# A vision tower on one core: a pipeline one step shorter, with every engine's order of work rearranged

## The diff under test

Two constants move: the half steps from the last exponents of an image to its attention output (7 to 6), and the steps from a tile's projection to the end (9 to 8); a rounding term in `projection_steps` goes from -1 to 0. The call lists of all five engine loops are put into another order with other offsets. No instruction is added to a tile or taken from it. On TensorE, seen against the same scores, `transpose_xn` stands ahead of `project_out`, `transpose_xr` and one `transpose_max` stand around the embedding, `transpose_yr` belongs to a tile one step further back, and `ffn_out` stands at the end of the step. In the diff the SyncE (DMA) loop, which is reordered in the same way, is left out.

```diff
@@ -80,7 +80,7 @@
         turn.append(top[-1])
         for g in range(GROUPS):
             soft.append(max(soft[-1] + 1 if soft else 0, turn[-1] + 2))
-        out.append(soft[-1] + 7)
+        out.append(soft[-1] + 6)
     return top, turn, soft, out
 
 
@@ -91,12 +91,12 @@
 def projection_steps():
     steps = []
     for i in range(TILES):
-        steps.append(max(steps[-1] + 1 if steps else 0, (OUT_AT[final_image(i)] + -1) // 2))
+        steps.append(max(steps[-1] + 1 if steps else 0, (OUT_AT[final_image(i)] + 0) // 2))
     return steps
 
 
 PROJ_AT = projection_steps()
-STEPS = PROJ_AT[-1] + 9
+STEPS = PROJ_AT[-1] + 8
 
 
 def tile_at(s):
...
@@ -701,46 +701,46 @@
             pe.wait_ge(setup_pool, SETUP_POOL)
             pe.wait_ge(setup_dve, 1)
             for s in range(-1, STEPS):
+                for i in tile_at(s - 3):
+                    project_qk(i)
+                for n in at(MAX_AT, 2 * s):
+                    max_scores(n)
+                for i in at(PROJ_AT, s - 2):
+                    ffn_in(i)
+                for n in at(EXP_AT, 2 * s - 2):
+                    weigh_values(n)
+                if s == 2:
+                    turn_tables()
                 for n in at(EXP_AT, 2 * s - 1):
                     weigh_values(n)
                 for n in at(EXP_AT, 2 * s):
                     exp_scores(n)
+                for i in tile_at(s - 2):
+                    transpose_xn(i)
+                if s == SUM_STEP + 1:
+                    weight_sums()
                 for i in at(PROJ_AT, s):
                     project_out(i)
-                if s == SUM_STEP + 1:
-                    weight_sums()
                 for i in tile_at(s - 3):
                     project_v(i)
-                for i in at(PROJ_AT, s - 1):
-                    transpose_xr(i)
                 for n in at(MAX_AT, 2 * s + 1):
                     max_scores(n)
-                if s == 2:
-                    turn_tables()
-                for i in at(PROJ_AT, s - 7):
-                    ffn_out(i)
-                for i in tile_at(s - 2):
-                    transpose_xn(i)
+                for i in at(PROJ_AT, s - 6):
+                    transpose_yr(i)
+                for b in at(NMAX_AT, 2 * s):
+                    transpose_max(b)
                 for i in tile_at(s):
                     embed(i)
                 if s >= TILES + LATE:
                     keep_busy(s)
-                for i in at(PROJ_AT, s - 5):
-                    transpose_yr(i)
+                for i in at(PROJ_AT, s - 1):
+                    transpose_xr(i)
+                for b in at(NMAX_AT, 2 * s + 1):
+                    transpose_max(b)
                 for n in at(EXP_AT, 2 * s + 1):
                     exp_scores(n)
-                for b in at(NMAX_AT, 2 * s):
-                    transpose_max(b)
-                for b in at(NMAX_AT, 2 * s + 1):
-                    transpose_max(b)
-                for i in tile_at(s - 2):
-                    project_qk(i)
-                for n in at(MAX_AT, 2 * s + 2):
-                    max_scores(n)
-                for i in at(PROJ_AT, s - 1):
-                    ffn_in(i)
-                for n in at(EXP_AT, 2 * s):
-                    weigh_values(n)
+                for i in at(PROJ_AT, s - 6):
+                    ffn_out(i)
 
         @block.scalar
         def _(act):
@@ -874,42 +874,42 @@
             act.wait_ge(setup_pool, SETUP_POOL)
             permute_weights()
             for s in range(-1, STEPS):
-                for i in at(PROJ_AT, s - 3):
-                    tanh_gate(i)
-                for n in at(EXP_AT, 2 * s - 4):
+                for n in at(EXP_AT, 2 * s - 3):
                     copy_o(n)
                 for i in at(PROJ_AT, s - 2):
-                    round_x(i)
+                    even_x(i)
+                for n in at(EXP_AT, 2 * s - 2):
+                    exps(n)
+                for i in tile_at(s - 3):
+                    copy_xT(i)
+                for i in at(PROJ_AT, s - 4):
+                    sum_squares(i)
+                for i in tile_at(s - 4):
+                    copy_v(i)
+                for i in at(PROJ_AT, s - 6):
+                    even_y(i)
+                for b in at(NMAX_AT, 2 * s - 2):
+                    copy_maxT(b)
+                for i in at(PROJ_AT, s - 7):
+                    copy_yiT(i)
+                for i in at(PROJ_AT, s - 5):
+                    round_y(i)
+                for i in at(PROJ_AT, s - 2):
+                    copy_xiT(i)
+                for b in at(NMAX_AT, 2 * s - 1):
+                    copy_maxT(b)
+                for n in at(EXP_AT, 2 * s - 1):
+                    exps(n)
                 if s == 2:
                     copy_tables()
-                for i in at(PROJ_AT, s - 2):
-                    even_x(i)
-                for n in at(EXP_AT, 2 * s - 3):
-                    copy_o(n)
-                for n in at(EXP_AT, 2 * s - 2):
-                    exps(n)
-                for i in tile_at(s - 4):
-                    copy_v(i)
-                for i in at(PROJ_AT, s - 5):
-                    even_y(i)
-                for i in at(PROJ_AT, s - 2):
-                    copy_xiT(i)
-                for i in tile_at(s - 3):
-                    copy_xT(i)
-                for i in at(PROJ_AT, s - 3):
-                    sum_squares(i)
-                for i in at(PROJ_AT, s - 4):
-                    round_y(i)
-                for i in at(PROJ_AT, s - 6):
-                    copy_yiT(i)
-                for n in at(EXP_AT, 2 * s - 1):
-                    exps(n)
-                for b in at(NMAX_AT, 2 * s - 1):
-                    copy_maxT(b)
-                for b in at(NMAX_AT, 2 * s - 2):
-                    copy_maxT(b)
                 for i in tile_at(s - 3):
                     copy_qk(i)
+                for i in at(PROJ_AT, s - 2):
+                    tanh_gate(i)
+                for n in at(EXP_AT, 2 * s - 2):
+                    copy_o(n)
+                for i in at(PROJ_AT, s - 1):
+                    round_x(i)
 
         @block.vector
         def _(dve):
@@ -1057,46 +1057,46 @@
             dve.memset(qkT[:, 0:GROUPS, :], 0.0).then_inc(qkT_cleared, 1)
             dve.memset(qkT[:, GROUPS:2 * GROUPS, :], 1.0).then_inc(qkT_cleared, 1)
             for s in range(-1, STEPS):
-                if s == SUM_STEP + 3:
-                    round_wout()
-                for b in at(OUT_AT, 2 * s + 2):
-                    invert(b)
-                for i in at(PROJ_AT, s - 1):
-                    stats(i, h2_ready, st2, mv2, stats2)
-                for n in at(MAX_AT, 2 * s - 1):
-                    row_max(n)
-                for i in at(PROJ_AT, s - 8):
-                    finish(i)
-                if s == SUM_STEP:
-                    sum_weights()
-                for b in at(OUT_AT, 2 * s + 3):
-                    invert(b)
-                for i in at(PROJ_AT, s - 1):
-                    gain_x(i)
                 for b in at(OUT_AT, 2 * s):
                     normalise(b)
-                for i in at(PROJ_AT, s - 3):
-                    max_y(i)
-                for b in at(OUT_AT, 2 * s + 1):
+                for b in at(OUT_AT, 2 * s - 1):
                     normalise(b)
-                for i in tile_at(s - 1):
-                    add_bias(i)
-                if s == SUM_STEP + 2:
-                    round_win()
-                for i in at(PROJ_AT, s - 1):
-                    quant_x(i)
                 for n in at(MAX_AT, 2 * s):
                     row_max(n)
                 for i in at(PROJ_AT, s - 2):
                     gated(i)
-                for i in at(PROJ_AT, s - 3):
+                for i in at(PROJ_AT, s - 4):
                     quant_y(i)
                 for i in tile_at(s - 1):
                     stats(i, h_ready, st1, mv1, stats1)
+                if s == SUM_STEP:
+                    sum_weights()
                 for i in at(PROJ_AT, s):
                     residual(i)
+                if s == SUM_STEP + 2:
+                    round_win()
+                for b in at(OUT_AT, 2 * s + 4):
+                    invert(b)
+                for i in at(PROJ_AT, s):
+                    stats(i, h2_ready, st2, mv2, stats2)
+                for n in at(MAX_AT, 2 * s + 1):
+                    row_max(n)
                 if s == SUM_STEP + 1:
                     scale_weights()
+                for i in at(PROJ_AT, s):
+                    gain_x(i)
+                for i in tile_at(s):
+                    add_bias(i)
+                for i in at(PROJ_AT, s - 3):
+                    max_y(i)
+                for i in at(PROJ_AT, s):
+                    quant_x(i)
+                if s == SUM_STEP + 3:
+                    round_wout()
+                for i in at(PROJ_AT, s - 6):
+                    finish(i)
+                for b in at(OUT_AT, 2 * s + 3):
+                    invert(b)
 
```

(58 more changed lines are left out.)

## What the kernel has to compute

```python
patches = patchify(images)                              # (64, 196, 768)
hidden = jnp.einsum('npd,hd->nph', patches, W_lin) + b_lin
h = concat([cls_tok, cls_token, hidden])                # (64, 198, 192)
# attention, 12 heads of 16, on layernorm(h)
qkv = x @ w_qkv.T
q = _rope(q * scale); k = _rope(k)
attn = softmax(einsum('bhid,bhjd->bhij', q, k))
h = h + (einsum('bhij,bhjd->bhid', attn, v) -> heads joined) @ w_proj.T + b_proj
# feed-forward, on layernorm(h)
bitlinear(x, w, g): x_norm = x * rsqrt(mean(x*x) + 1e-6) * g
                    x_q = round(x_norm * 127/max|x_norm|) * max|x_norm|/127   # per token
                    w_q = clip(round(w / mean|w|), -1, 1) * mean|w|
                    return x_q @ w_q.T
up, gate = split(bitlinear(x, w_in, g_in))              # 2 x 512
h = h + bitlinear(silu(gate) * up, w_out, g_out)        # 512 -> 192
```

## Baseline

| what | value |
|---|---|
| median of 3 runs (lowest, highest) | 1190.31 us (1190.08, 1194.06) |
| the profiled execution, its own time | 1195.66 us |
| its span | 1193.9 us |
| granted TensorE clock, mean | 0.989 of full speed |
| TensorE (PE) busy | 1135.8 us, 95% |
| ScalarE (ACT) busy | 962.2 us, 81% |
| VectorE (DVE) busy | 957.7 us, 80% |
| GpSimd (POOL) busy | 904.4 us, 76% |
| chain that ended last, share of PE | 83% |
| DMA engines busy, q1 | 39.7% |

### Its profile

One profiled execution on the slowest core, in us unless ns is written; L12 is line 12 of the kernel. 1 busy time (PEld: TensorE's weight loads), 2 busy tenths in 40 slices (PEclk: granted clock), 3 DMA queues, 4 the chain that ended last, 5 costly groups with the idle time before them and its releaser, 6 DMA issues.

```text
span 1193.9 us, 37826 instructions
## 1 busy us (share of the span) xinstructions
PE 1135.8 (95%) x12728; PEld 886.6 (74%) x12728; DVE 957.7 (80%) x2335; ACT 962.2 (81%) x1843; POOL 904.4 (76%) x1613
## 2 busy tenths in 40 slices
PE   6788999999999999999999999999999999999888
PEld 6676777777777777777777777777777777776556
DVE  3555788888888888888888888898888888888785
ACT  2345788888888888888888888888888888888785
POOL 4845898888788888878778878888878888786364
PEclk9889999999999999999999999999999999999999
DMA  8524334443434444444434444444443544322110
GB/s 223 152 61 113 104 100 109 130 114 95 121 100 121 116 120 113 117 112 113 123 86 123 122 110 102 114 113 106 115 122 96 130 115 115 91 76 70 41 45 30
DMA packets 205042, 127.61 MB, mean 107 GB/s; under 512 B 58257, under 2 KB 204246, under 8 KB 204758
## 3 DMA queue, kind: packets, MB, share of 16 engines
q1 hardware_dynamic: 202928, 123.63, 39.7%
q10 hardware_dynamic: 1926, 1.58, 0.5%
HBM read 64.92 MB, written 10.64 MB: 63 GB/s over the span
## 4 chain that ended last, share of the span: by engine, by line
PE 83%; ACT 6%; DVE 4%; issue 3%; DMA 2%; POOL 1%; SPq 1%; POOLq 0%; ACTq 0%; DVEq 0%
PE turn L566 16%; PE score L628 14%; PE turn L650 10%; PE turn L679 7%; PE turn L596 7%; PE score L608 7%; ACT prob L789 5%; PE turn L637 5%; PE turn L658 4%; PE turn L697 3%; PE turn L659 2%; DVE nmax L973 2%; PE turn L548 2%; PE turn L576 2%; PE turn L687 2%
## 5 line engine op out<-in xcount | busy, mean ns | idle before, releaser
L973 DVE TENSOR_REDUCE nmax<-score 99x8 f32<-99x1584 f32 x192 | 347.3, 1809 | 143.3 <-PE score L608 143.1
L789 ACT ACTIVATE prob<-score 99x1584 f32<-99x1584 f32 x192 | 286.5, 1492 | 76.8 <-PE score L628 76.1
L566 PE MATMUL turn<-wlin,xp 128*128 128x192 f32 x1188 | 218.6, 336 | 8.9 <-DMA xp<-in_x 8.5
L566 PEld LDWEIGHTS turn<-wlin,xp 128*128 128x128 f32 x1188 | 198.8, 197 | 10.1 <-issue 9.6
L628 PE MATMUL score<-qkT 32*99 32x198 f32 x3072 | 179.9, 348 | 8.2 <-DVE nmax L973 8.1
L1168 POOL TENSOR_TENSOR yg<-early,gout 128x512 f32<-128x512 f32 x99 | 126.2, 1274 | 41.9 <-DVE early L1033 39.3
L628 PEld LDWEIGHTS score<-qkT 32*99 32x99 f32 x3072 | 116.5, 161 | 51.2 <-issue 42.0
L596 PE MATMUL turn<-xT,wqkv 96*128 96x128 f32 x1188 | 153.6, 279 | 0.0
L650 PE MATMUL turn<-prob,vaug 99*32 99x198 f32 x3072 | 151.3, 337 | 0.0
L596 PEld LDWEIGHTS turn<-xT,wqkv 96*128 96x128 f32 x1188 | 140.5, 192 | 8.5 <-issue 8.5
L650 PEld LDWEIGHTS turn<-prob,vaug 99*32 99x32 f32 x3072 | 90.1, 110 | 63.2 <-issue 39.8
(11 more groups left out here) (98 smaller groups left out, 2286.4 us busy)
## 6 DMA issues: line engine op xcount, KB each, us to landing
xp<-in_x SPq DMA_DIRECT2D x63, 588.0 KB, 5.0
qkT<-qkd SPq DMA_DIRECT2D x168, 96.0 KB, 2.3
orec<-rden_kept SPq DMA_DIRECT2D x192, 49.5 KB
out<-h SPq DMA_DIRECT2D x99, 96.0 KB, 1.9
tab<-joined SPq DMA_DIRECT2D x98, 96.0 KB, 2.5
onum<-osb SPq DMA_DIRECT2D x64, 99.0 KB, 2.5
vaug<-vt SPq DMA_DIRECT2D x30, 148.5 KB
onum<-osb SPq DMA_DIRECT2D x64, 49.5 KB, 2.1
```

The costliest lines, as they stand in the source:

```text
L566: last = pe.matmul(turn[:, k, 0:D], xp[:, c, place:place + TILE], wlin[:, c, :], start=(c == 0), stop=(c == KC - 1))
L789: act.activation(prob[:, :, 4 * g:4 * g + 4, :].rearrange("p t r n -> p r t n"), score[0:TT, :, 0:2 * TOKENS].rearrange("p r (t n) -> p r ...
L973: dve.tensor_reduce(nmax[:, b % 2, :, g:HEADS:GROUPS].rearrange("p t r -> p r t"), score[0:TT, :, 0:2 * TOKENS].rearrange("p r (t n) -> p ...
```

## Measured

Slower: a run takes 1.2% more time than it did.

The kernel after took 1206.88 us in the median (1201.87 to 1208.58) against 1191.21 us for the kernel before on the same chip: 1.0121 times the time, with a 95% interval of 1.0085 to 1.0157. The profiled executions differ by 12.9 us of span, 1206.8 against 1193.9.

What follows compares the result with a forecast made beforehand. The prediction took TensorE to bound the kernel where the change acts; 3 us of score-buffer waits plus 1.3 us at the end, off 1190.3 us, gave about 1186 us, range 1174 to 1199.

Steps and rivals of the forecast that it cites:

- the other engines have 26 to 38 us to spare in 200: Between 400 and 600 us: TensorE busy 197.09 of 200 us; VectorE, ScalarE and GpSimd have 26 to 38 us spare.
- the steady stretch can give back only TensorE's idle time: Steady tiles: no instruction leaves a tile, so only TensorE's idle time can be saved; 3 us taken off.
- 3 of the 5.3 us of waits on the score buffer: TensorE, 200 to 1000 us: of 4.2 us waiting for exponents and 1.1 us for maxima, 3 us go.
- the longer product between the scores: TensorE, odd exponent scores to next maxima scores: second feed-forward product, 0.44 us, replaces two transposes of 0.27 us; 0.17 us more cover.
- one group of idle products at the end: After the last feed-forward product: one of two groups of idle products, 2.63 us together, goes, saving about 1.3 us.
- the rest of the end: Rest of the 44 us at the end: a chain through all engines, its length hardly altered by the new offsets.
- strongest way to the other side: GpSimd's gain on y waits for ScalarE's rounding; 99 tiles wait some 0.2 us more; about 1210 us; slower by over 0.5%: 0.24.

## Looking back

### Why the prediction was wrong

The prediction was 1186 us, with a range from 1174 to 1199 us, and 1206.9 us were measured.

**The main cause.** The loss has two causes, of about one size, both in the rearranged orders and neither in the shorter pipeline. One is on VectorE: the gain on x (`gain_x`) now stands directly behind the 1.81 us score maximum. The two instructions of GpSimd's `norm_factor`, which start during that maximum, grow from 0.745 to 2.182 us for each tile, since GpSimd is shut out until the gain has ended, and GpSimd becomes the engine that sets the pace: it makes up 46% of the chain that ended last, and TensorE 20% instead of 83%. With only the row maximum of yg (`max_y`) moved in between, the kernel took 1196.6 us and the stall was gone. The other is on the DMA queue: the transposed maxima, on which the scores for the exponents wait, are issued behind three copies of inverse denominators that wait for a store. With only the maxima put ahead of these copies the kernel took 1198.6 us. With both moves it took 1182.1 us, 0.65% faster than the kernel before, with the shorter pipeline kept. As ratios to the kernel before:

| | inverse denominators ahead of maxima | behind them |
|---|---|---|
| gain directly behind the score maximum | 1.0121 (the changed kernel) | 1.0067 |
| row maximum of yg in between | 1.0052 | 0.9935 |

From the fastest corner the stall alone costs 1.3% and the late DMA alone 1.2%; together they cost 1.9%, less than their sum. The intervals of 1.0067 (1.005 to 1.0084) and 1.0052 (1.0031 to 1.0073) overlap, so that which is the larger is not shown. The price of the late DMA holds more than waits: in the profiled execution with the row maximum of yg in between, TensorE's granted clock fell to about half behind waits of 1.75 to 2.54 us for it.

**Steps of the prediction, one by one.**

- It said that TensorE bounds the kernel and that the other engines have 26 to 38 us to spare in 200, so that the steady stretch can give back only TensorE's idle time. This is the step that failed. It took the busy times of the engines as given in any order. GpSimd's rose by 106.5 us on the same instructions, because of what VectorE ran beside them, and used up its waits of about 1.1 us a tile (80.6 us over 72 tiles from 200 to 1000 us in before; 8.9 us over 70 tiles in after). So 70 steady tiles took 10.4 us more, where the prediction took 3 us off in all. TensorE's busy time was not given either: with both causes taken out it is 758.3 us for 70 tiles that took 769.6 us before.
- It left the order of the DMA queue out, and nothing in it could have given the second cause.
- It said that 3 of the 5.3 us of waits on the score buffer would go. Those waits did go: 0.9 us are left, in the changed kernel and with both causes taken out. That the longer product between the scores did it was not tested by itself. And it is not what makes the kernel without the two causes 7.5 us faster than the kernel before: there TensorE's waits in all are longer over 70 tiles (13.7 us against 5.6), and what shrank is its busy time, by 0.16 us a tile. The output projection gives 0.07 us of that (34.7 us instead of 39.6 over 70 tiles); where the rest comes from was not isolated.
- It said that one group of idle products at the end would go, for 1.3 us. It did: 1.33 us stand there instead of 2.63. But it said too that the rest of the end would hardly alter, and from the bias of tile 90 to the end the changed kernel takes 225.0 us where before took 220.1. With both causes taken out it is 217.0 us.
- Its strongest way to the other side was 1210 us, by GpSimd's gain on y waiting for ScalarE's rounding and delaying the rounding of q and k. The time and the end of the chain were near: TensorE waits 9.5 us for the rounded q and k from 200 to 1000 us. The cause was another: GpSimd's wait for that rounding is 0.6 us in the whole run. That 1210 us lies near the measured time is luck.

**Who is in conflict with whom.** The held GpSimd instructions end right behind the gain on x, which reads h and gin, both in SBUF. The Trainium skill, page "SBUF — State Buffer", section "Who interferes with whom", states that "A DVE instruction with two SBUF inputs contends with a GpSimd instruction that reads SBUF". The traces agree: with the final residual or the row maximum of yg in its place, one SBUF input each, the second of the two, a power, took 0.55 us. In these traces the hold begins already while the gain waits in its queue: one GpSimd instruction was held from 515.57 to 517.48 us, and the gain itself ran only from 517.01 to 517.42 us. In the changed kernel none of the two instructions of `norm_factor` that started in the first 0.15 us of a maximum with the gain behind it was held, and all that started more than 0.30 us into it were. That it is the second SBUF input that matters, and not something else about the gain, is argued from that section and these counterparts; a gain with one SBUF input was not tried.

### What to carry to other kernels

Reordering an engine's static list changes not only its waits but how long instructions of its neighbour take: read in both engines' timelines which instruction follows a long one, and, as far as this one pair shows, keep a VectorE instruction with two SBUF inputs from standing directly behind a long one while GpSimd has work on the path. A stall like this sets a pace of its own. With it, the order of before took 11.19 us a tile from tile 20 to tile 90, and the changed order with the DMA queue mended 11.20; GpSimd waited for others only 1.7 and 3.6 us over the 70 tiles. Without it they took 11.16 and 11.03 us, so that the stall cost 5.4 us in the one and some 16 us in the other. How much GpSimd waited without it does not tell the price: that was 1.1 us a tile in the first and 1.4 us in the second. In a queue of DMA issues, put the transfer on which the critical engine waits ahead of those that stand behind a store of their own.

### What was not expected of the hardware

A GpSimd instruction on 128 numbers, 0.19 us long, took up to 2.03 us though the VectorE instruction in its way ran for only 0.41 us; the rest was the instruction ahead of it in VectorE's queue, beside which GpSimd otherwise runs freely. When `norm_factor` was moved out of the way, the next instructions of GpSimd took the hold in its place: 1.65 instead of 0.34 us.
